# Stage two: up product ahead of the down product, router a block later, row scaling on ScalarE

**Profiler page.** The page is one execution under the profiler, slowest core; times in us unless marked ns, Lnnn a source line. Parts: engine busy times, 40 slices in busy tenths (PEclk is TensorE's granted clock), DMA queues, the critical chain, the costliest instruction groups (busy, mean ns, idle before and its releaser), DMA issues.

```text
span 915.5 us, 18727 instructions
## 1 busy us (share of the span) xinstructions
PE 857.3 (94%) x6020; PEld 722.9 (79%) x6021; DVE 650.0 (71%) x1475; ACT 402.2 (44%) x825; POOL 465.5 (51%) x441
## 2 busy tenths in 40 slices
PE   6899999999999978999999888999999999999985
PEld 4677777777777767888888677998998899888863
DVE  6856776567765774777777887767777677676876
ACT  4332333333333332332332145666666666666634
POOL 0332233433234241465555456776777777777454
PEclk9999999999999998999999899999999999999998
DMA  9461111211112017222322349999999999999975
GB/s 340 145 253 47 48 47 46 92 46 46 46 55 72 25 47 240 88 98 87 108 88 87 115 134 293 293 293 287 291 297 296 293 290 290 292 289 228 247 206 197
DMA packets 72430, 155.24 MB, mean 170 GB/s; under 512 B 9904, under 2 KB 10560, under 8 KB 72000
## 3 DMA queue, kind: packets, MB, share of 16 engines
q1 hardware_dynamic: 50240, 99.81, 33.7%
q0 software_dynamic: 22144, 54.85, 23.5%
HBM read 110.55 MB, written 44.07 MB: 169 GB/s over the span
## 4 chain that ended last, share of the span: by engine, by line
PE 68%; DVE 15%; issue 7%; ACT 4%; DMA 3%; POOL 1%; DVEq 0%; SPq 0%; ACTq 0%; POOLq 0%
PE ps L629 24%; PE ps L1029 18%; PE ps L1049 10%; PE ps L1018 3%; PE ps L734 2%; DVE arena L1514 2%; PE ps L724 2%; DVE arena L1453 1%; DMA xg<-x_rows,place_token 1%; DMA arena<-in_xT 1%; DVE arena L1447 1%; PE ps L810 1%; PE ps L895 1%; ACT o_hi L1267 1%; ACT arena L1119 1%
## 5 line engine op out<-in xcount | busy, mean ns | idle before, releaser
L2170 POOL DMA_INDIRECT y_rows<-arena,place_token x92 | 154.6, 1681 | 66.5 <-issue 48.3
L2159 POOL DMA_INDIRECT xg<-x_rows,place_token x96 | 94.4, 984 | 41.8 <-issue 27.1
L1029 PE MATMUL ps<-arena,raw 128*128 128x192 f32 x576 | 98.2, 327 | 1.4 <-DVE arena L1877 1.3
L1029 PEld LDWEIGHTS ps<-arena,raw 128*128 128x128 f32 x576 | 94.5, 190 | 4.8 <-issue 2.5
L629 PE MATMUL ps<-w_hi,x_hi 128*128 128x512 f32 (+1 forms) x324 | 76.1, 357 | 9.1 <-ACT arena L1119 4.7
L2025 POOL TENSOR_TENSOR arena<-arena,attn_pack 128x512 f32<-128x512 f32 x12 | 15.6, 1304 | 119.1 <-DVE arena L1465 119.1
L1029 PE MATMUL ps<-arena,mid_flat 128*128 128x192 f32 x432 | 73.2, 326 | 0.0
L629 PE MATMUL ps<-w_hi,x_lo 128*128 128x512 f32 (+1 forms) x324 | 73.2, 348 | 0.0
L1029 PEld LDWEIGHTS ps<-arena,mid_flat 128*128 128x128 f32 x432 | 71.0, 190 | 2.2 <-DVE arena L1877 0.3
L629 PE MATMUL ps<-w_lo,x_hi 128*128 128x512 f32 (+1 forms) x324 | 71.7, 343 | 0.0
L629 PEld LDWEIGHTS ps<-w_hi,x_hi 128*128 128x128 f32 x324 | 51.3, 189 | 21.1 <-issue 8.3
(11 more groups left out here) (281 smaller groups left out, 2067.1 us busy)
## 6 DMA issues: line engine op xcount, KB each, us to landing
raw<-in_gu SPq DMA_DIRECT2D x24, 768.0 KB
mid_flat<-in_gu SPq DMA_DIRECT2D x18, 768.0 KB
raw<-in_dn SPq DMA_DIRECT2D x24, 256.0 KB
y_rows<-zero SPq DMA_DIRECT2D x20, 256.0 KB
mid_flat<-in_dn SPq DMA_DIRECT2D x18, 256.0 KB
arena<-in_gu SPq DMA_DIRECT2D x6, 768.0 KB
arena<-in_xT SPq DMA_DIRECT2D x16, 256.0 KB
x_res<-in_x SPq DMA_DIRECT2D x16, 256.0 KB, 2.8
```

The source lines that it names most:

```text
L1029: m = pe.matmul(out, wgu[slot][:, q, part * P:(part + 1) * P], xgT[:, p, q, :], start=(q == 0), stop=(q == KC - 1))
L2159: pool.indirect_dma_start(out=xg[:, place, h, :], out_offset=None, in_=x2_d, in_offset=bass.IndirectOffsetOnAxis(ap=place_token[:, 2 * n + ...
L2170: pool.indirect_dma_start(out=y2_d if p and n < DUAL else y_d, out_offset=bass.IndirectOffsetOnAxis(ap=place_token[:, 2 * n + h:2 * n + h ...
```

**Old kernel.**

| what | value |
|---|---|
| time, median of 3 | 908.78 us |
| profiled execution, span | 915.5 us |
| TensorE matmul busy in the span | 857.3 us (94%) |
| VectorE, ScalarE, GpSimd busy | 650.0, 402.2, 465.5 us |
| chain that ended last, by engine | PE 68%, DVE 15%, issue 7%, ACT 4% |
| router matmuls in stage two | 18.8 us, x152 |
| residual sums, statistics and row scaling on VectorE, x19 each | 13.1, 13.2 and 11.9 us |

**Computes.**

```python
x = _layernorm(x + _L0_attn_ref(x, ...))                       # stage one
# stage two: four experts, chosen by the token's id; weights are ctx_2048[e] (512 x 512)
for e in range(E):
    g = _silu(einsum('bsd,fd->bsf', x, ctx[e]))
    u = einsum('bsd,fd->bsf', x, ctx[e])
    y = einsum('bsf,df->bsd', g * u, ctx[e])
    out = where(expert_ids == e, y, out)
x = _layernorm(x + out)
# stage three: router over 128 experts (48 kept), softmax, top 8, gated experts, weighted sum
logits = x @ gate_weight.T
...
x = _layernorm(x + _L0_ffn_ref(x, ...))
```

**Patch.** TensorE's block is reordered: transposes of the normalized rows two tiles back (before: one tile back), of the next tile's rows, and of the hidden rows; then the router, then the up product of the next tile, then the down product. VectorE now takes residual sum and statistics at the start of the following block, computes a shift (minus mean times inverse deviation) in place of the row scaling, and does the routing work around the two halves of the hidden rows. ScalarE scales the rows with that shift and the inverse deviation. GpSimd scatters the rows one tile later. The work after the last tile is rearranged to match.

```diff
@@ -897,20 +897,20 @@
 
             def b_tile(j, p, k, left, place):
                 if is_later(j):
-                    route(p, k - 1)
-                turn_h(p, k, 0)
+                    turn_x2(p, k - 1, (place - 2) % 4)
                 e = expert_of(j)
                 if left:
                     turn_x(*after_it(p, k), (place + 1) % 4)
+                turn_h(p, k, 0)
                 turn_h(p, k, 1)
-                if not is_first(j):
-                    turn_x2(*before_it(p, k), (place - 1) % 4)
+                if is_later(j):
+                    route(p, k - 1)
+                if left:
+                    up(j + 1, *after_it(p, k))
                 pe.wait_ge(o_high, NT + 2 * k + p + 1)
                 at_least(pe, r2_made, 2 * k + p)
                 three_passes(ps[:, BY, :], o_hi, o_lo, expert_part(w_hi, e), expert_part(w_lo, e),
                              (h1_copied, 2 * k + p + 1)).then_inc(y1_made, 1)
-                if left:
-                    up(j + 1, *after_it(p, k))
...
             slot_tiles(pe, b_tile)
+            turn_x2((SLOT_T - 2) % 2, (SLOT_T - 2) // 2, (SLOT_T - 2) % 4)
+            keep_warm(BH, 3)
             route((SLOT_T - 2) % 2, (SLOT_T - 2) // 2)
-            keep_warm(BH, 3)
             turn_x2((SLOT_T - 1) % 2, (SLOT_T - 1) // 2, (SLOT_T - 1) % 4)
             route((SLOT_T - 1) % 2, (SLOT_T - 1) // 2)
...
-            def front(p, k):
+            def front(p, k, half):
                 at_least(act, h1_made, 2 * (2 * k + p))
-                for half in range(2):
-                    cols = slice(half * HALF_D, (half + 1) * HALF_D)
-                    act.wait_ge(s_made, 2 * (2 * k + p) + half + 1)
-                    act.activation(s_act[:, cols], ps[:, BS + half, 0:HALF_D], ACT.Silu).then_inc(s_silu, 1)
+                cols = slice(half * HALF_D, (half + 1) * HALF_D)
+                act.wait_ge(s_made, 2 * (2 * k + p) + half + 1)
+                act.activation(s_act[:, cols], ps[:, BS + half, 0:HALF_D], ACT.Silu).then_inc(s_silu, 1)
+
+            def finish_x2(p, k, place):
+                act.wait_ge(shift_made, 2 * k + p + 1)
+                at_least(act, x2_kept[p], 16 * (k - 1))
+                at_least(act, y_seeded[p], 16 * (k - 1))
+                act.activation(x2o[:, place, 0:D], r2[:, :], ACT.Identity, bias=shift2[:, 0:1], scale=rstd2[:, 0:1]).then_inc(x2_made, 1)
...
                 act.activation(es[:, :], logits[:, :], ACT.Tanh, bias=neg_max[:, 0:1], scale=0.25).then_inc(es_made, 1)
 
             def b_tile(j, p, k, left, place):
+                if is_later(j):
+                    copy_x2(p, k - 1)
+                if left:
+                    high_x1(*after_it(p, k))
                 act.wait_ge(h1_turned, 2 * k + p + 1)
                 at_least(act, y1_made, 2 * k + p)
                 act.activation(whole(o_hi).rearrange("p k t -> p (k t)"), ps[:, BH, :], ACT.Copy).then_inc(o_high, 1)
+                if not is_first(j):
+                    finish_x2(*before_it(p, k), (place - 1) % 4)
                 if left:
-                    high_x1(*after_it(p, k))
+                    front(*after_it(p, k), 0)
                 if is_later(j):
                     exps(p, k - 1)
-                if not is_first(j):
-                    copy_x2(*before_it(p, k))
                 if left:
-                    front(*after_it(p, k))
+                    front(*after_it(p, k), 1)
 
             high_x1(0, 0)
-            front(0, 0)
+            front(0, 0, 0)
+            front(0, 0, 1)
             slot_tiles(act, b_tile)
+            copy_x2((SLOT_T - 2) % 2, (SLOT_T - 2) // 2)
+            finish_x2((SLOT_T - 1) % 2, (SLOT_T - 1) // 2, (SLOT_T - 1) % 4)
             exps((SLOT_T - 2) % 2, (SLOT_T - 2) // 2)
             copy_x2((SLOT_T - 1) % 2, (SLOT_T - 1) // 2)
             exps((SLOT_T - 1) % 2, (SLOT_T - 1) // 2)
...
-            def b_tile(j, p, k, left, place):
-                if is_later(j):
-                    route(p, k - 1)
-                low_h(p, k)
-                if left:
-                    low_x1(*after_it(p, k))
-                if is_later(j):
-                    route_weights(p, k - 1, (place - 2) % 4)
-                dve.wait_ge(y1_made, 2 * k + p + 1)
-                at_least(dve, x2_made, 2 * k + p)
+            def r2_of(p, k, place):
+                j = 2 * k + p
+                dve.wait_ge(y1_made, j + 1)
+                at_least(dve, x2_made, j)
                 if is_first(j):
                     dve.wait_ge(x1_got[0], 16)
                 dve.tensor_tensor(r2[:, :], ps[:, BY, :], x1g[:, place, :], ALU.add).then_inc(r2_made, 1)
-                dve.wait_ge(r2_made, 2 * k + p + 1)
+                dve.wait_ge(r2_made, j + 1)
                 dve.bn_stats(stat2[:, :], r2[:, :]).then_inc(stat_made, 1)
+
+            def mean_of(p, k):
                 dve.wait_ge(stat_made, NT + 2 * k + p + 1)
                 settle(dve)
                 dve.bn_aggr(mv2[:, :], stat2[:, :]).then_inc(mv_made, 1)
+
+            def shift_x2(p, k):
+                dve.wait_ge(rstd_made, NT + 2 * k + p + 1)
+                dve.scalar_tensor_tensor(shift2[:, :], mv2[:, 0:1], -1.0, rstd2[:, :], ALU.mult, ALU.mult).then_inc(shift_made, 1)
+
+            def b_tile(j, p, k, left, place):
+                if not is_first(j):
+                    r2_of(*before_it(p, k), (place - 1) % 4)
+                    mean_of(*before_it(p, k))
+                if left:
+                    low_x1(*after_it(p, k))
+                low_h(p, k)
+                if not is_first(j):
+                    shift_x2(*before_it(p, k))
+                if is_later(j):
+                    route(p, k - 1)
                 if left:
                     hidden(*after_it(p, k), 0)
+                if is_later(j):
+                    flag_chosen(p, k - 1, (place - 2) % 4)
+                if left:
                     hidden(*after_it(p, k), 1)
-                else:
-                    route(*before_it(p, k))
-                dve.wait_ge(rstd_made, NT + 2 * k + p + 1)
-                at_least(dve, x2_kept[p], 16 * (k - 1))
-                at_least(dve, y_seeded[p], 16 * (k - 1))
-                dve.tensor_scalar(x2o[:, place, 0:D], r2[:, :], mv2[:, 0:1], rstd2[:, 0:1], ALU.subtract, ALU.mult).then_inc(x2_made, 1)
+                if is_later(j):
+                    route_weights(p, k - 1, (place - 2) % 4)
 
             low_x1(0, 0)
             low_ctx(2, (1,))
@@ -1750,9 +1777,13 @@
             hidden(0, 0, 0)
             hidden(0, 0, 1)
             slot_tiles(dve, b_tile)
-            route_weights((SLOT_T - 2) % 2, (SLOT_T - 2) // 2, (SLOT_T - 2) % 4)
-            route((SLOT_T - 1) % 2, (SLOT_T - 1) // 2)
-            route_weights((SLOT_T - 1) % 2, (SLOT_T - 1) // 2, (SLOT_T - 1) % 4)
+            r2_of((SLOT_T - 1) % 2, (SLOT_T - 1) // 2, (SLOT_T - 1) % 4)
+            mean_of((SLOT_T - 1) % 2, (SLOT_T - 1) // 2)
+            shift_x2((SLOT_T - 1) % 2, (SLOT_T - 1) // 2)
+            for j in (SLOT_T - 2, SLOT_T - 1):
+                route(j % 2, j // 2)
+                flag_chosen(j % 2, j // 2, j % 4)
+                route_weights(j % 2, j // 2, j % 4)
...
-            def b_tile(j, p, k, left, place):
-                if left == 2:
-                    gather(j + 2, p, k + 1, (place + 2) % 4)
+            def rstd2_of(p, k):
                 pool.wait_ge(mv_made, NT + 2 * k + p + 1)
                 settle(pool)
                 pool.tensor_scalar(ve2[:, :], mv2[:, 1:2], 1.0, LN_EPS, ALU.mult, ALU.add).then_inc(ve_made, 1)
                 pool.wait_ge(ve_made, NT + 2 * k + p + 1)
                 pool.tensor_tensor(rstd2[:, :], ve2[:, :], minus_half[:, 0:1], ALU.pow).then_inc(rstd_made, 1)
-                if is_later(j):
+
+            def b_tile(j, p, k, left, place):
+                if left == 2:
+                    gather(j + 2, p, k + 1, (place + 2) % 4)
+                if j:
+                    rstd2_of(*before_it(p, k))
+                if j > 2 and left:
+                    scatter_x2(j - 3, *before_it(p, k - 1), (place - 3) % 4)
+                if j > 1:
+                    if left:
+                        seed_y(j - 2, p, k - 1, (place - 2) % 4)
                     scatter_flags(j - 2, p, k - 1, (place - 2) % 4)
-                    if left:
-                        scatter_x2(j - 2, p, k - 1, (place - 2) % 4)
-                        seed_y(j - 2, p, k - 1, (place - 2) % 4)
...
+            scatter_x2(*tile_of(SLOT_T - 4))
+            rstd2_of((SLOT_T - 1) % 2, (SLOT_T - 1) // 2)
             for j in (SLOT_T - 3, SLOT_T - 2):
                 scatter_x2(*tile_of(j))
                 seed_y(*tile_of(j))
```

(8 more changed lines are left out.)

**Effect.** New time over old: 0.9942, so faster.

The changed kernel takes 903.06 us (median of five runs, 899.93 to 904.83) against 908.78 us; the ratio is 0.9942 with a 95% interval of 0.992 to 0.9964, so it is faster by 5.3 us, 3.3 to 7.3. The profiled execution of the kernel after has a span of 902.6 us. So a second trace of the kernel before was taken as a control; its span is 905.0 us.

The account below looks back on a forecast made before the run. TensorE was taken to bound stage two, with gaps: 7 to 8 us of idle time won in the tiles, 0.7 us lost at the end, net some 6.5 us, giving 902.3 us, range 896.5 to 908.

Parts of the forecast that it names:

- 2.87 us of up product cover the copies: Stage two, TensorE's new order: the up product, 2.87 us, runs while the hidden rows are copied, so the down product need not wait.
- residual sum, statistics and scaling get a whole block: Stage two, normalized rows: their residual sum, statistics and scaling get a whole block of time; no size given.
- some 0.4 to 0.45 us a tile over about 18 tiles: 7 to 8 us: Stage two's tiles: most of TensorE's idle time, about 0.45 us a tile, goes, winning 7 to 8 us.
- Which I estimate at 0.7 us more: End of stage two: router work of the last tile but one follows VectorE's shift, costing 0.7 us more.
- VectorE gives away the row scaling: Middle of stage two: VectorE's busy 109 of 144 us fall, and ScalarE, 43 busy, has room for the scaling.
- The strongest way to the other side: Stage two: VectorE's new order makes up and down products wait as long in new places; with the longer end, 911 us.

**Why the total was right and its parts were not.**

The prediction was 902.3 us (896.5 to 908), the measured time 903.06 us. The forecast, that the change takes TensorE's waits out of the tiles and gives a little back at the end, was right. That the total came so close was luck: it was added up from 7 to 8 us won in the tiles and 0.7 us lost at the end; the traces have 4.8 us won in the tiles, 3.3 us won in the first tile, which was not in the sum, and 2.7 us lost at the end.

**The main cause.** The new order takes waits off TensorE, which sets the pace of stage two. In 134 us of the stage's middle TensorE is idle for 0.51 us after, against 5.08 us in a repeated trace of the kernel before; the middle of the stage falls from 146.32 to 141.51 us. What made TensorE wait was that the copy of the hidden rows was wanted soon after their transposes, with only the transposes of the normalized rows between. Moving only the router and the transposes of the normalized rows to their new places, so that the router stands between, with the up product left behind the down product, takes this wait away (5.1 us in the middle before, none after) and gives 904.81 us, 0.43% less; the whole change takes 903.06 us, 0.58% less, and 901.43 us if VectorE keeps the row scaling. So most of the gain needs these moves only, those of the next tile's rows in the first tile among them.

**"2.87 us of up product cover the copies" was not what mattered most.** The prediction gave the up product's new place the credit for the cover; the router's place alone covered the copy. By the traces the whole change has 2.8 us less in the middle and 1.1 us more at the end than the router's moves alone, and 2.15 of these 2.8 us are time ahead of the transposes of the next tile's rows: GpSimd issues their fetch about 3.5 us ahead of them with the router moved alone, about 9.5 us in the whole change, where by its code it no longer waits for the statistics of the block's own tile. That the prediction had in the words "residual sum, statistics and scaling get a whole block", without a number. No run parts the later statistics from the up product's place, and in time the intervals of the two kernels overlap, so this last share rests on traces.

**The step "some 0.4 to 0.45 us a tile over about 18 tiles: 7 to 8 us" was too large.** It measured 4.8 us, about 0.27 us a tile. Nearly all idle time went, but the trace from which it was counted had six tiles of 8.76 to 9.05 us; in the repeated trace the tiles last 8.36 to 8.48 us, and after the change mostly 8.1 to 8.3.

**The first tile was not in the sum.** It is 3.28 us shorter. In the old order TensorE waits there for the hidden rows before it may transpose the next tile's rows, which need a DMA only. Its granted clock fell to 0.50, the 1.2 GHz level, in all three traces with that order, in this wait of 1.3 us or within 1 us behind it; shortly before, with 1.2 us of matmuls between, TensorE had waited 1.75 us for the low weights. The first down product ran wholly or in part at that clock. With the next rows' transposes first, the clock stayed at 1.00, the 2.4 GHz level, in four of five traces, although the wait for the low weights was the same. That order alone, in the first tile only, takes the first tile from 12.73 to 10.06 us in the trace and the kernel by 0.19% (0.05 to 0.33) in time, and raises the mean granted clock of a launch from 0.9883 to 0.9914. The Trainium skill, "TensorE: Matmul & The Clock Gate", section "What's actually happening", says that the throttled state is the default and activity releases it, and that the length of the cold stretch differs from run to run; the stretches at 0.50 in the first tile do differ, about 7 us in three traces and about 10 us in one.

**"Which I estimate at 0.7 us more" for the end was too small.** The end is 2.74 us longer, and three pieces, 0.67, 1.35 and 0.75 us, add up to it. The first is the one that was estimated: VectorE's router work for the last tile but one now stands behind the shift, and from the start of the last statistics' final step to the flags of that tile it is 2.39 us, before 1.72. Two more were missed. VectorE still has routing weights of an earlier tile to do when the last down product ends, as no up product follows it any more: the last residual sum starts 1.55 us after TensorE is through with it, before 0.20. And TensorE waits 2.71 us for the last normalized rows, before 1.28; its clock falls to 0.50 in this wait, and the last router product takes 1.94 us, where in the two traces of before the clock fell only during or behind that product and it took 1.09 and 1.29 us. From those flags to the last logits it is 3.70 us, before 2.95. With VectorE's weights put behind the statistics and TensorE kept busy in the wait by matmuls on zeros, the residual sum started after 0.20 us and the clock stayed at 1.00, but the shift and with it the flags then came 0.70 us later, the matmuls on zeros ran too long, and the end still took 21.12 of 21.97 us. So the two pieces are seen in the trace; that removing both would give them back whole is not shown.

**"VectorE gives away the row scaling" carried nothing.** ScalarE's scaling alone in the old order took 909.03 us against 908.2, and the new order without it 901.43 us. ScalarE had the room, but VectorE had waits to fill: in the middle of the kernel after it waits 19.1 us for silu.

**The strongest way to the other side did not come.** It was that VectorE's new order, statistics and routing first, would make the products wait as long in new places, for 911 us. In the middle of the kernel after, the profile lists a single wait of TensorE, of 0.2 us.

**What to carry to other kernels.**

When a pipelined stage's engine waits a little in every tile, look first for the products that stand directly behind what they need, and move the ones that can be a block late; relief of an engine that itself waits brings nothing. Count the first and the last tile by themselves: a block that was hidden under another engine's work in the middle has no cover at the end, and a wait there can cost the clock as well. When one wait is removed, see how far ahead the next tile's data is asked for: the time may then hang on that. Take a per-tile figure that is to be multiplied by 18 from two traces, not from one.

**What was not expected of the hardware.**

- Scaling 128x512 elements from SBUF by ScalarE with a bias and a scale per partition took 816 ns, where VectorE's form took 551 ns in the new order. The Trainium skill, "ScalarE: Activation LUTs", section "What ACT_TABLE_LOAD costs", gives 186 ns plus 0.833 ns an element for immediate operands and some 93 ns for each pointer operand, by which an estimate is 799 ns; the trace agrees.
- VectorE's same scaling took 682 ns on average in the middle of the control and 551 ns in the new order. In the five traces that have it, 95 times in all, it took 590 to 800 ns whenever an indirect DMA instruction of GpSimd had begun 0.49 us or more before it and still ran, and 535 to 570 ns in every other case. Where the scaling began 0.14 to 0.24 us before GpSimd's instruction, that one took 1.24 to 1.34 us in place of 0.96 to 1.07.
- A matmul on zeros of 128x256 in f32 is recorded as two pieces of about 0.22 us at clock 1.00, so ten of them last 4.55 us.
